# Column values of a sort step read from PSUM in place of SBUF

### What does this kernel compute?

```python
def spline_conv(x, row, col, basis, idx, W, b):
    z = jnp.einsum('ni,kio->nko', x, W).reshape(N * K, Fout)
    gathered = z[col[:, None] * K + idx]
    msg = jnp.einsum('es,eso->eo', basis, gathered)
    out = jax.ops.segment_sum(msg, row, num_segments=N)
    deg = jax.ops.segment_sum(jnp.ones_like(msg[:, 0]), row, num_segments=N)
    return out / jnp.maximum(deg, 1.0)[:, None] + b
...
mi = jnp.zeros_like(x).at[dst].add(ex1)
mo = jnp.zeros_like(x).at[src].add(ex2)
```

### Which lines change?

ScalarE copies the step's eight values of `hi16` and of `sa16` from SBUF (f16) to a PSUM tile `ptr` (f32) that the loop does not otherwise use, one half of it for odd and one for even steps. It does so for step k + 1 at the start of its step k, once VectorE has finished the comparisons of step k - 1, and signals a new semaphore. VectorE's two comparisons wait for that semaphore and take their broadcast column operand from `ptr`. The other comparisons of the step (`bucket_cells`) still read `hi16` and `sa16` in SBUF.

```diff
+    s_column = sem("s_columns_of_step")
...
-            def alike(out, of, column, k):
+            def alike(out, of, column):
                 return dve.tensor_tensor(out, of.rearrange("p (t e) -> p t e", t=STEP),
-                                         column[:, ds(k * STEP, STEP)].unsqueeze(2).to_broadcast([P, STEP, P]),
-                                         ALU.is_equal)
+                                         column.unsqueeze(2).to_broadcast([P, STEP, P]), ALU.is_equal)
...
-                st.add(alike(same[:, half, :, :], rows[:, half, 0, :], hi16, k))
-                st.add(alike(same_b[:, half, :, :], rows[:, half, 1, :], sa16, k))
+                dve.wait_ge(s_column, k + 1)
+                st.add(alike(same[:, half, :, :], rows[:, half, 0, :], ptr[:, half, 0:STEP]))
+                st.add(alike(same_b[:, half, :, :], rows[:, half, 1, :], ptr[:, half, STEP:2 * STEP]))
                 bucket_cells(dve, k, half)
...
         def _(act):
+            def columns(k, half):
+                act.wait_ge(s_row_free, k + 1)
+                act.activation(ptr[:, half, 0:STEP], hi16[:, ds(k * STEP, STEP)], ACT.Copy)
+                act.activation(ptr[:, half, STEP:2 * STEP], sa16[:, ds(k * STEP, STEP)], ACT.Copy).then_inc(s_column, 1)
+
             def step(i, r, follows):
                 k, half = i * DEEP + r, r % 2
+                if follows:
+                    columns(k + 1, (r + 1) % 2)
                 act.wait_ge(s_cnt, k + 1)
                 act.wait_ge(s_gat, k + 1)
...
+            columns(0, 0)
             all_steps(act, step)
```

### What does the profiler show before the change?

One profiled execution on the slowest core, in us unless ns is written; L12 is line 12 of the kernel. 1 busy time (PEld: TensorE's weight loads), 2 busy tenths in 40 slices (PEclk: granted clock), 3 DMA queues, 4 the chain that ended last, 5 costly groups with the idle time before them and its releaser, 6 DMA issues. The chain is left out here.

```text
span 14339.7 us, 414245 instructions
## 1 busy us (share of the span) xinstructions
PE 10087.9 (70%) x156361; PEld 8506.1 (59%) x156362; DVE 7530.8 (53%) x18528; ACT 4613.2 (32%) x11707; POOL 6070.4 (42%) x5974
## 2 busy tenths in 40 slices
PE   7566666657366666666677757777787776888888
PEld 7556555546244444444565545666666665888887
DVE  6667666757333333333344434444444444777776
ACT  0001000035122222222233322222222224777776
POOL 0477777743455545455433314444444441111111
PEclk6555555555566666666777767777777776555555
DMA  0222223310222222222211111111111112444443
GB/s 32 45 62 67 64 62 64 64 31 8 76 74 74 74 74 75 74 74 74 69 42 48 42 27 37 35 36 36 35 36 36 34 36 57 115 116 116 115 115 91
DMA packets 850556, 875.92 MB, mean 61 GB/s; under 512 B 629005, under 2 KB 632517, under 8 KB 849966
## 3 DMA queue, kind: packets, MB, share of 16 engines
q1 hardware_dynamic: 622830, 526.55, 13.2%
q0 software_dynamic: 227648, 348.32, 9.9%
HBM read 631.25 MB, written 135.27 MB: 53 GB/s over the span
## 5 line engine op out<-in xcount | busy, mean ns | idle before, releaser
L1611 PE MATMUL c_py<-c_products,c_weights 125*64 125x128 f32 x18944 | 1630.8, 302 | 675.0 <-issue 669.7
L769 POOL DMA_INDIRECT edges_by_rank<-rank_stage,rank_idx x1568 | 1844.7, 1176 | 602.0 <-issue 575.0
L1883 POOL DMA_INDIRECT edges_b<-c_send_rows,c_send_idx x1184 | 1277.9, 1079 | 1902.8 <-DMA c_send_idx<-edge_idx 1586.7
L1556 ACT ACTIVATE c_products<-c_pa 125x512 f32<-125x512 f32 x2368 | 1222.8, 602 | 2391.5 <-remote 1424.9
L1600 PE MATMUL c_pa<-c_near_apart,c_basis 32*125 32x128 f32 x18944 | 1247.0, 315 | 983.2 <-issue 734.5
L1611 PEld LDWEIGHTS c_py<-c_products,c_weights 125*64 125x64 f32 x18944 | 1236.6, 150 | 982.9 <-issue 927.2
L1431 POOL DMA_INDIRECT c_near_ranked<-h_rows,c_idx x1568 | 1597.9, 1019 | 478.1 <-issue 477.8
L1516 DVE TENSOR_TENSOR c_basis<-c_outer,c_hats 128x1000 f32<-128x1000 f32 x296 | 355.4, 1201 | 2745.9 <-PE c_pa L1600 2229.3
L1600 PEld LDWEIGHTS c_pa<-c_near_apart,c_basis 32*125 32x125 f32 x18944 | 958.5, 208 | 1297.4 <-issue 1295.7
L2042 ACT ACTIVATE c_products<-c_pa 125x256 f32<-125x256 f32 x2368 | 713.9, 386 | 2275.5 <-PE c_pa L2125 1411.0
L2125 PE MATMUL c_pa<-c_near_apart,c_basis 32*125 32x128 f32 x18944 | 1180.9, 334 | 242.7 <-issue 201.3
(11 more groups left out here) (402 smaller groups left out, 21318.8 us busy)
## 6 DMA issues: line engine op xcount, KB each, us to landing
rows<-local_rows POOLq DMA_DIRECT2D x548, 256.0 KB, 4.1
own_d<-hparts SPq DMA_DIRECT2D x2192, 48.0 KB, 2.9
hi_rows_in<-hi_rows SPq DMA_DIRECT2D x392, 256.0 KB
c_dst_rows_in<-dst_rows SPq DMA_DIRECT2D x148, 512.0 KB
near_by_rank<-c_near_ranked SPq DMA_DIRECT2D x98, 768.0 KB
rows_both<-hi_rows SPq DMA_DIRECT2D x196, 196.0 KB
near_h<-c_near_h SPq DMA_DIRECT2D x74, 512.0 KB
c_near<-near_h SPq DMA_DIRECT2D x148, 256.0 KB, 2.7
```

Source lines behind the costliest of these rows:

```text
L769: pool.indirect_dma_start(g.ranked, bass.IndirectOffsetOnAxis(idx[:, r, q:q + 1], 0), stage[:, r, q, :], None, bounds_check=last_rank, oob ...
L1556: last = act.activation(by_round[:, half, r, rnd], pa[0:K3, r, 0:TR * P].rearrange("p (f e) -> p f e", f=width), ACT.Copy)
L1611: last = pe.matmul(py[n * width:(n + 1) * width, 0:P], weights[:, f, :], outer[:, half, f, :], start=(f < KP), stop=(f >= width - KP))
L1883: pool.indirect_dma_start(g.edges_b, bass.IndirectOffsetOnAxis(sending.idx[:, n, q:q + 1], 0), sending.rows[:, n, q, :], None, bounds_chec ...
```

### How long did it take before?

| | |
|---|---|
| median of 3 runs | 11127.0 us (11125.73 to 11129.64) |
| span of the profiled execution | 14339.7 us |
| sort loop in the profiled execution | about 565 to 2965 us |
| busy in the span: TensorE / VectorE / ScalarE / GpSimd | 70% / 53% / 32% / 42% |
| GpSimd busy from 565 to 2965 us | 1821.85 us of 2400 us |
| VectorE busy from 560 to 2960 us | 1686.12 us of 2400 us |
| TensorE busy from 560 to 2960 us | 1499.79 us of 2400 us |
| ScalarE busy from 560 to 2960 us | 233.51 us of 2400 us |
| granted TensorE clock in that stretch | 0.50 |

### Did it help?

Change in run time: -2.2%.

| | before | after |
|---|---|---|
| median | 11127.7 us | 10893.7 us (10883.6 to 10900.6) |
| ratio | | 0.9784, interval 0.9772 to 0.9796 |
| span of the profiled execution | 14339.7 us | 10898.9 us |
| last issue of the sort loop starts at | 2993.9 us | 2653.0 us |
| the same in the second profile of the kernel before (span 11135.4 us) | 2883.2 us | |

The change takes 234 us off; the forecast was 157 us, and the lower end of the range lay 1.3 us above the measured time.

The account below looks back on a forecast made before the run. The prediction took GpSimd's issue queue to bound the sort loop. Of 307 us of issue waits it gave the comparisons 57%, about 175 us, and forecast 10970 us (157 us off), range 10895 to 11090.

Parts of the forecast that it names:

- GpSimd is the limit of the loop: Sort loop: eight issues a step, 8 x (0.98 + 0.30) = 10.2 us, outlast VectorE's own step of about 9.3 us.
- The waits come from VectorE's second SBUF operand: Sort loop: long issues wait for VectorE's second SBUF read, 307 us; columns in PSUM leave the comparisons one SBUF operand.
- chance arrivals: Sort loop: an issue's wait for the running VectorE instruction goes with its length squared; comparisons 57% of 307 us.
- 307 us: Sort loop: total cost of issue waits, (1176 - 980) ns x 1568, mean less median over all issues.
- masking and the one-hot comparisons still block: Sort loop: masking (681 ns each) and the one-hot comparisons go on holding issues after the change.
- the direct part: Sort loop: waits caused by the two comparisons themselves, claimed at about 175 us.
- The squares: Sort loop: squared lengths of VectorE operations; the two comparisons give 2 x 1.21² = 2.9 of 5.1.
- The way to a slower kernel: Sort loop: copies and semaphore queued on ScalarE hold VectorE 0.3 us a step, issues not eased: 11185 us; slower 0.06.

Follow-up runs that it names:

- second profile of the kernel before: The kernel before, profiled again with no edit, because its first profiled execution was 3200 us longer than the timed ones; measured 11137.2 us.
- seven variants of the sort loop: Kernel before with copies unused, first or second comparison only, mask only, or comparisons halved; the change with mask, or longer VectorE step: 10899.9 to 11185.3 us.
- 102 us in another: The change, plus the second convolution's tiles outer and real in a PSUM bank of their own: 10795.9 us, ratio 0.968.

### Why was the prediction right in its mechanism and too small in its size?

**The main cause.** The kernel is 234 us faster because the eight indirect DMA issues of a sort step, which run back to back on GpSimd and set the loop's pace, no longer wait for the two comparisons on VectorE, nor for the masking into which a held issue used to push the next one. The 1568 issues took 1831 us before (1845 in the longer first profile) and 1603 after, 228 us less (241); minimum and median did not move.

**GpSimd is the limit of the loop: right.** The prediction took GpSimd's queue of issues, and not VectorE's step, as what sets the pace. With one more instruction of about 1.08 us in every VectorE step, 210 us of work, the changed kernel took 10927 us against 10898. Over the kernel before, the change and seven variants of the sort loop, the issue time lay between 1598 and 1882 us, and time less issue time stayed between 9292 and 9315 us.

**The waits come from VectorE's second SBUF operand: right.** With the copies made and waited for, but the comparisons reading SBUF, the kernel took 11150 us against 11156 before. The comparisons themselves take 1211 ns from PSUM and 1216 ns from SBUF, as forecast. The Trainium skill gives such a rule in "SBUF — State Buffer", section "Who interferes with whom": a VectorE instruction with two SBUF inputs contends with a GpSimd instruction that reads SBUF, since its second input comes through the shared read interface, and one with at most one SBUF input does not, outside the modes in which it uses both port pairs. This case's traces agree where the issues of indirect DMAs are concerned: with the columns in PSUM no issue was held by a comparison or by another instruction on one PSUM and one SBUF operand, and issues were held for up to 1.1 us by instructions with two. `hot_turned`, with a single tile as input, stood beside waits of up to 0.5 us; in which mode it ran is not shown. The same section also says that `tensor_tensor`, the instruction of the comparisons and the masking, did not stall a DMA in a probe, and infers a reason; for these indirect issues the measurement decides otherwise, with 0.98 us alone and up to 2.07 us held. The page's section "Summary: rules for kernel authors" has the later one blocked until the first finishes. Halving the comparisons, which cut the wait from 0.99 to 0.52 us, agrees; the 1.09 us that 53 issues waited in the masking, whose instructions are 0.68 us long, go beyond it.

**The size: wrong, and this is the step that failed.** The prediction took the waits as those of chance arrivals, each instruction costing in proportion to the square of its length, gave the comparisons 57% of 307 us, 175 us, and left the rest as it was ("masking and the one-hot comparisons still block"). What that left out is the knock-on. In half of the steps an issue started 1.2 us after the first comparison and was held 0.99 us by the second; the one behind it then started just as the masking did and was held for another 0.87 us. The masking's share, some 83 us over the loop, fell to about 8 with the change, though the masking still reads two SBUF operands. The comparisons themselves held issues for 130 us in the 170 steps looked at, about 150 us over the loop. Together that is 225 us, and between the two profiles the issues lost 1831 - 1603 = 228 us.

**The sum of the direct part came near by luck.** The squares give both comparisons the same, 88 us each. Counted in the second profile of the kernel before, the first held issues for about 56 us over the loop and the second for 95; in the first profile, which the prediction was read from, for about 26 and 145. The sums, 150 and 171 us, lie near 175, but the rule has neither of the two right.

**The waits do not add up by instruction.** Two instructions of the same length differed wholly: with only the first comparison reading PSUM the kernel took 11185 us, 29 more than before; with only the second, 10946 us, 210 less. Freeing the masking gave 91 us to the kernel before and nothing to the one with the change. By the prediction's squares, the first two would have given 88 us each and the third 55 us in both. The prediction could have seen it: in the profile that it was read from, in 121 of the 161 steps from 700 to 2700 us the issue held beside the second comparison was followed by one held in the masking, which took 1.46 or 2.07 us.

**The way to a slower kernel: not met.** The prediction feared that ScalarE's copies and their semaphore would hold VectorE 0.3 us a step. With the copies made and not used, the kernel took 11150 us beside 11156: they cost nothing measurable.

### What carries over to other kernels?

Where GpSimd issues DMAs back to back and their mean is well above their median, look which VectorE instructions with two SBUF operands run beside the long ones, and try to move a small operand of them into PSUM: here that gave 234 us in one loop and 102 us in another. Do not price such instructions one by one: here the queue met them at a few fixed phases, a held issue moved all behind it, and freeing one instruction gave most of the gain, nothing or a loss. List the start of the issues relative to a fixed instruction of the step first, and see which wait feeds the next.

### What was not expected of the hardware?

- Taking away a conflict made the kernel slower: with the first comparison alone on PSUM the mean issue rose from 1168 to 1200 ns.
- The masking, a multiplication of f16 tiles of 1024 elements, took 679 ns with its mask read from PSUM as f16 and 681 ns with it in SBUF, while the comparisons, whose column operand is broadcast along the row, took 1216 and 1211 ns either way.
- Waits in the masking had two lengths, 0.48 and 1.09 us, for issues that started at the same point within 0.02 us. The longer one ends with the second of the two masking instructions and is longer than either. What decides between them stays open.
- The other long waits fit a need of SBUF about 0.13 us after the issue's start and end with the instruction that runs then. That point is read from the timelines, not measured by itself. Why the steps fall into two kinds, with the issue at 0.5 or at 1.2 us, stays open.
